# Products that nobody reads in TensorE's idle times around a decoder layer's router chain

## Chip, cores and metric

The kernel runs on 1 core of one Trainium2 chip. The metric is the device time of one execution in microseconds (us); lower is better. TensorE (PE), VectorE (DVE), ScalarE (ACT), GpSimd (POOL) and SyncE (SP) each run their own program and meet at semaphores.

## What is computed

One decoder layer over 8 rows (batch entries) of 256 tokens and 128 features. Each row goes through three blocks, each followed by a residual sum and a layer norm:

```python
x = _layernorm(x + _L0_attn_ref(x, ...))            # 64 heads (4 branches x 16), softplus scores, sinks
x = _layernorm(x + _L0_xattn_ref(x, ctx_1024, ...)) # 16 query heads over 1601 context positions, ternary weights
x = _layernorm(x + _L0_ffn_ref(x, ...))             # a shared expert and 8 routed ones

# the router inside the third block
logits = x @ gate_w.T
top_id = jnp.argmax(logits, axis=-1)
score = jax.nn.sigmoid(jnp.max(logits, axis=-1))
xs = x * score[:, None]
```

Each expert is `silu(x @ wg.T) * (x @ wu.T) @ wd.T` with 256 hidden features.

## The kernel before

Rows are software-pipelined by hand. While the first attention of row i runs (`attention1(i)`), the engines also finish an earlier row, b = i - 3: its output projection after the second attention, its second layer norm, its router and its experts. The second attention's softmax of row i - 2 and its maxima of row i - 1 come after that, in `between(i)` and `maxima_and_softmax2(i)`. There is no scheduler: each engine's program is written out in order, and a semaphore counts each hand-over.

The first attention works through its heads in four groups, g = 0 to 3. A group has ten units of scores (`scores(u)`, 512 columns of PSUM each, L928), which ACT turns into softplus (L678); unit u needs the softplus of unit u - 3. POOL masks the causal part (L550), ACT gates (Silu, L693), DVE thresholds (L1504, 16 instructions a group), and PE multiplies with the values (L1019). Three units of the next group are computed ahead.

In group 0 of row i (i from 3 on) the other row's chain to the router is laid between these. On DVE it stands ahead of the group's thresholds: normalise, quantise, OQB (L1643). PE, having done the scores of the group and three ahead, waits for OQB and transposes it (`tail(b, 5)`, L844), ACT copies it to OQT, PE multiplies with the output weights (`tail(b, 7)`, y2, L1190), DVE makes the residual and the layer norm X (L1646 to L1346), PE transposes X (`route(b, 0)`), ACT copies X2T, PE makes the logits (`route(b, 2)`, L1121). DVE then has eight thresholds, the router's steps (L1684 on), four thresholds, and CR, the router's weights (L1698). In group 1 PE does its scores and then spreads CR over the partitions (`spread_inputs`, L1075: 24 products of 128 columns here), DVE multiplies with X2T to XE (L1655), and the experts begin with the gate product of expert 0 (L1081).

`tail_banks(b)` names the PSUM banks of the chain: MISC and S[1], or MISC twice for one row. S[0] is free from the last softmax of row i - 3's second attention until the spread. MT is what ACT copies last (L792) before the next row's first attention starts; OUT is a finished row's output (DVE, L1346). The lines of the profile are those of this kernel; the changed one is 2 to 12 lines longer at the same places.

Of the kernel before, what the change touches and what calls it, by code (L numbers as in the profile page):

```python
# [63 lines left out]
WINDOW = {0: {}, 1: {3: 0}, 2: {0: 1, 2: 2, 3: 3}, 3: {0: 4, 2: 5, 3: 6}}  # L64
HIDDEN = {0: {}, 1: {2: 0}, 2: {0: 1, 1: 2, 2: 3}, 3: {0: 4, 1: 5, 2: 6}}
AHEAD = 3
NAT_AT = {5: 0, 7: 1}
QB = 64
HEAD = 5 * BR * QB
# [53 lines left out]
def head_at(p):  # L123

    return p // 4 * 4 + (0, 2, 1, 3)[p % 4]


def at(name, b, k):

    return b * PER[name] + k  # L130
# [29 lines left out]
def build(nc, x, ctx_t, wqA, wqB, wkA, wkB, wv, bqA, bqB, bkA, bkB, bv, sinks, vnull, wo, wob,  # L160
          w2q, w2kv, w2o, gamma, beta, gate_w, ffn_g, ffn_u, ffn_d, rope_cos, rope_sin, heads, ident, out):
    ctx = ExitStack()
    with ctx:
        def sb(name, shape, dt=F32):
            return ctx.enter_context(nc.sbuf_tensor(name, shape, dt))
# [18 lines left out]
        WQA, WQB = sb("WQA", [P, BR * P]), sb("WQB", [P, BR * P])  # L184
        WKA, WKB, WV = sb("WKA", [P, P]), sb("WKB", [P, P]), sb("WV", [P, P])
# [98 lines left out]
        S = (SS[:, 0, :], SS[:, 1, :])  # L284
# [5 lines left out]
        def ts(v):  # L290
            return slice(v * P, (v + 1) * P)

        def half(r):
            return slice(64 * r, 64 * r + 64)
# [544 lines left out]
        def _(pe):  # L839
# [44 lines left out]
            def project_context(b, k):  # L884
# [18 lines left out]
                elif k in (9, 10):  # L903
# [4 lines left out]
                    else:  # L908
# [2 lines left out]
                                                      for n in (range(8), range(8, NT))[k - 9]], identH[:]  # L911
                               ).then_inc(sem["kT_ps"], 1)

            def attention1(b):
                pe.wait_ge(sem["kstack"], at("kstack", b, PER["kstack"]))
                pe.wait_ge(sem["qstack"], at("qstack", b, PER["qstack"]))
                if b:
                    pe.wait_ge(sem["kT_sb"], at("kT_sb", b - 1, 2))
                if b >= 2:
                    pe.wait_ge(sem["mx_read"], at("mx_read", b - 2, NPAIR))  # L920
                if b >= 3:
                    pe.wait_ge(sem["sexp"], at("sexp", b - 3, NX))

                def block_scores(u, h, rows, cols, keys, block):

                    r, n = half(h % 2), h // 2
                    q = QS1[r, n, :].rearrange("p (h b t) -> p h b t", h=TH, b=BR)
                    return pe.matmul(Z[u % 3][rows, cols:cols + BR * QB], KS1[r, n, keys],  # L928
                                     q[:, block // 2, :, QB * (block % 2):QB * (block % 2) + QB],
                                     start=True, stop=True)  # L930

                def scores(u):
                    h, k = head_at(u // 5 * 2), u % 5
                    if u >= 3:
                        pe.wait_ge(sem["zsp"], at("zsp", b, u - 2))
                    if k in (0, 3):
                        h += k // 3 * 2
                        for cols, block in ((0, (0, 3)), (256, (2, 3))):
                            for r in range(2):
                                keys = ((0, 128), (128, 192))[cols // 256][r]  # L940
                                last = block_scores(u, h, half(r), cols, slice(keys, keys + QB), block[r])
                    elif k in (1, 4):
                        for c in range(2):
                            last = block_scores(u, h + k // 4 * 2, slice(0, P), 256 * c, slice(0, P), 2 + c)
                    else:
                        for c in range(2):
                            last = block_scores(u, h + 2 * c, slice(0, P), 256 * c, slice(0, P), 1)
                    last.then_inc(sem["z"], 1)

                def ahead(g, n):  # L950
                    if g < NH // 4 - 1:
                        scores(GZ * (g + 1) + n)

                for g in range(NH // 4):
                    for n in range(AHEAD if g else 0, GZ):
                        if g >= 2 and n in NAT_AT:
                            rows_of_heads(b, g - 2, NAT_AT[n])
                        scores(GZ * g + n)
                    experts = list(WINDOW[g].values()) if b >= 3 else []
                    if len(experts) == 3:  # L960
                        gate_product(b - 3, experts[0])
                        ahead(g, 0)
                        up_product(b - 3, experts[0])
                        ahead(g, 1)
                        ahead(g, 2)
                        down(b - 3, experts[0] - 1)
                        gate_product(b - 3, experts[1])
                        values(b, g - 1, 0)
                        values(b, g - 1, 1)
                        up_product(b - 3, experts[1])  # L970
                        down(b - 3, experts[0])
                        gate_product(b - 3, experts[2])
                        values(b, g - 1, 2)
                        up_product(b - 3, experts[2])
                        down(b - 3, experts[1])
                    else:
                        for n in range(AHEAD):
                            ahead(g, n)
                        if b >= 3 and g == 0:
                            tail(b - 3, 5)  # L980
                            tail(b - 3, 7)
                            route(b - 3, 0)
                            route(b - 3, 2)
                        if b >= 3 and g == 1:
                            spread_inputs(b - 3)
                            gate_product(b - 3, 0)
                            up_product(b - 3, 0)
                        if g:
                            for j in range(3):
                                values(b, g - 1, j)  # L990
                for t in range(TH):
                    rows_of_heads(b, NH // 4 - 2, t)
# [31 lines left out]
            def rows_of_heads(b, g, t):  # L1024
                pe.wait_ge(sem["av1_sb"], at("av1_sb", b, g + 1))
                transposes(AVB[t], [O1[:, t, ts(n)] for n in range(BR)], identF[:]).then_inc(sem["nat1"], 1)
# [33 lines left out]
            def spread_inputs(b):  # L1060

                pe.wait_ge(sem["route"], at("route", b, 1))
                if b in (B - 3, B - 2):
                    pe.wait_ge(sem["sexp"], at("sexp", b + 1, NX))
                    pe.wait_ge(sem["nat2_read"], at("nat2_read", b + 1, 2))
                elif b == B - 1:
                    pe.wait_ge(sem["silu"], at("silu", B - 2, E))
                    pe.wait_ge(sem["ln3_var"], at("ln3_var", B - 2, 1))
                for k in range(4):
                    if k == 3:  # L1070
                        pe.wait_ge(sem["xe"], at("xe", b, 1))
                    for e in (2 * k, 2 * k + 1):
                        for t in range(TH):
                            c = T * (e % 2) + P * t
                            last = pe.matmul((S[0], S[1], MISC, S[0])[k][:, c:c + P],  # L1075
                                             CR[:, t, e:e + 1].to_broadcast([P, P]), identF[:], start=True, stop=True)
                    last.then_inc(sem["bc"], 1)
# [35 lines left out]
            def route(b, k):  # L1113

                if k == 0:
                    pe.wait_ge(sem["x2"], at("x2", b, 1))
                    transposes(tail_banks(b)[0], [X2_[:, b % 2, t, :] for t in range(TH)], identF[:]).then_inc(sem["x2T_ps"], 1)
                elif k == 2:
                    pe.wait_ge(sem["x2T_sb"], at("x2T_sb", b, 1))
                    for t in range(TH):  # L1120
                        last = pe.matmul(tail_banks(b)[0][:, 8 * t:8 * t + 8], X2T[:, ts(t)], GW[:], start=True, stop=True)  # L1121
                    last.then_inc(sem["logits"], 1)
# [56 lines left out]
            def tail(b, k):  # L1179

                if k == 5:
                    pe.wait_ge(sem["oq"], at("oq", b, 1))
                    if b == B - 2:
                        pe.wait_ge(sem["mx_read"], at("mx_read", B - 1, NPAIR))
                    transposes(tail_banks(b)[0][:].bitcast(BF16), [OQB[:, t, :] for t in range(TH)], identB[:]
                               ).then_inc(sem["oqT_ps"], 1)
                elif k == 7:
                    pe.wait_ge(sem["oqT_sb"], at("oqT_sb", b, 1))
                    for t in range(TH):
                        last = pe.matmul(tail_banks(b)[1][:, ts(t)], OQT[:, ts(t)], W2T[:, 2, :], start=True, stop=True)  # L1190
                    last.then_inc(sem["y2"], 1)
# [662 lines left out]
```

## Time and profile before

| | us |
|---|---|
| median of 3 runs | 1749.6 |
| lowest, highest | 1745.33, 1765.74 |
| the profiled execution | 1763.08 |
| its span, first to last instruction | 1760.5 |
| mean granted TensorE clock in it | 0.832 of full |

The profile is one execution. Busy times are per engine. [...] An f32 product is recorded as two matmuls, so a count of records of f32 is twice that of products. A timeline row merges neighbouring instructions of one kind; the brackets at its end give the engine's idle time before it and what ended that.

### The profile page before, as it was taken

Reading aid. Unit: us, or ns where it says so; the run is one execution under the profiler, and the core shown is the slowest. Engines: PE = TensorE matmul, PEld = TensorE weight load, DVE = VectorE, ACT = ScalarE, POOL = GpSimd, SP = SyncE. Lnnn points to the kernel's source line nnn. Section 1 sums busy time; section 2 is a strip of 40 time slices with the busy share of each in tenths; the row PEclk is TensorE's granted clock in tenths of the full one; section 3 lists DMA queues with packets and bytes.
Section 4 is the critical chain, followed back from the end, with each engine's and each line's share of the span. In section 5 each row is a group of like instructions: output and inputs, shape, how many; then the busy total and the mean of one; then the engine's idle time right before and its main releaser. Section 6 shows DMA issues by size and latency. Waiting matters only on the chain. (4 is left out here: it accounts for less than half of the span.)

```text
span 1760.5 us, 23659 instructions
## 1 busy us (share of the span) xinstructions
PE 1321.9 (75%) x8861; PEld 585.5 (33%) x8861; DVE 1225.3 (70%) x2230; ACT 972.7 (55%) x1505; POOL 490.0 (28%) x574
## 2 busy tenths in 40 slices
PE   3275566667886988698868988798869882787878
PEld 1023223123223632354215522462235320116157
DVE  4284377957878788788779887977888782673133
ACT  0370660084677557764677467746776672472831
POOL 6143443151414231431324231414043101000000
PEclk9966566555996899689887999698969996698999
DMA  5101200220112001200120011101120001000000
GB/s 167 57 1 39 90 12 6 80 57 1 36 49 58 1 9 76 61 1 8 63 61 15 1 55 50 41 1 34 50 59 1 9 11 39 1 1 5 1 1 7
DMA packets 35410, 57.85 MB, mean 33 GB/s; under 512 B 2984, under 2 KB 27056, under 8 KB 33376
## 3 DMA queue, kind: packets, MB, share of 16 engines
q1 hardware_dynamic: 35296, 56.35, 9.9%
q8 instruction: 69, 1.13, 0.3%
q14 instruction: 45, 0.37, 0.1%
HBM read 42.78 MB, written 13.57 MB: 32 GB/s over the span
## 5 line engine op out<-in xcount | busy, mean ns | idle before, releaser
L752 ACT ACTIVATE PRB<-SS 128x512 f32<-128x512 f32 (+1 forms) x728 | 398.6, 596 | 218.2 <-PE SS L1146 217.7
L1588 DVE TENSOR_REDUCE PRB<-ZP 128x2 f32<-128x802 f32 x296 | 292.4, 988 | 100.9 <-PE ZP L1130 100.4
L1504 DVE SCALAR_TENSOR_TENSOR PRB<-PRB,SINKS 128x320 f32<-128x320 f32 x512 | 291.5, 636 | 86.0 <-ACT PRB L693 85.7
L1146 PE MATMUL SS<-QS,KS 64*128 64x512 bf16 x780 | 238.7, 403 | 91.5 <-ACT PRB L752 51.4
L550 POOL TENSOR_SCALAR_AFFINE_SELECT PRB<-PRB 64x512 f32<-64x512 f32 x256 | 188.7, 737 | 217.8 <-ACT PRB L678 202.3
L1588 DVE TENSOR_REDUCE PRB<-ZMA 128x2 f32<-128x802 f32 x216 | 213.4, 988 | 47.0 <-PE ZMA L1130 46.4
L1159 PE MATMUL ZMA<-PRB,V 128*9 128x512 f32 (+1 forms) x1664 | 230.9, 632 | 0.7 <-ACT PRB L744 0.6
L928 PE MATMUL ZP<-QS,KS 64*64 64x256 bf16 (+1 forms) x592 | 114.3, 378 | 69.7 <-ACT PRB L678 42.7
L678 ACT ACTIVATE PRB<-ZP 128x512 f32<-128x512 f32 x216 | 122.8, 607 | 67.0 <-PE ZP L928 66.1
L693 ACT ACTIVATE PRB<-PRB 128x1280 f32<-128x1280 f32 x128 | 154.3, 1260 | 3.3 <-POOL PRB L550 3.0
L1146 PEld LDWEIGHTS SS<-QS,KS 64*128 64x128 f16 x780 | 61.1, 96 | 266.3 <-ACT PRB L752 196.5
L1130 PE MATMUL ZP<-KS,QS 64*128 64x401 f16 x592 | 126.8, 373 | 24.0 <-DVE PRB L1588 23.5
L1019 PE MATMUL ZMA<-PRB,V 64*9 64x256 f32 (+1 forms) x1792 | 140.5, 453 | 3.4 <-DVE PR L1551 3.4
L720 ACT ACTIVATE PR<-SS 128x512 f32<-128x512 f32 x72 | 42.8, 594 | 176.1 <-PE SS L1081 176.1
L543 POOL TENSOR_TENSOR LST<-LST,NHALF 128x2 f32<-128x2 f32 x24 | 16.7, 697 | 339.2 <-DVE LST L1340 339.2
L1664 DVE TENSOR_TENSOR PR<-SS,PR 128x512 f32<-128x512 f32 x72 | 49.6, 688 | 82.6 <-PE SS L1081 47.8
L1130 PE MATMUL ZMA<-KS,QS 64*128 64x401 f16 x432 | 88.4, 370 | 17.6 <-DVE PRB L1588 17.5
L844 PE MATMUL ZMA<-identF,PR 128*128 128x128 f32 x320 | 60.1, 335 | 37.8 <-DVE PR L1533 33.1
L1081 PE MATMUL SS<-XE,FG 128*128 128x256 f32 x256 | 75.0, 419 | 6.3 <-ACT PR L720 6.3
L928 PEld LDWEIGHTS ZP<-QS,KS 64*64 64x64 f16 (+1 forms) x592 | 33.6, 119 | 137.6 <-ACT PRB L678 91.0
L1108 PE MATMUL MISC<-FD,PR 128*128 128x128 f32 x576 | 79.3, 282 | 0.0
L1108 PEld LDWEIGHTS MISC<-FD,PR 128*128 128x128 f32 x576 | 77.1, 197 | 5.1 <-issue 1.5
(240 smaller groups left out, 1836.3 us busy)
## 6 DMA issues: line engine op xcount, KB each, us to landing
QS<-q_scr SPq DMA_DIRECT2D x32, 384.0 KB
CIN<-in_ctx_t SPq DMA_DIRECT2D x8, 768.0 KB
q_scr<-PRB SPq DMA_DIRECT2D x8, 768.0 KB, 3.5
KS<-k_scr SPq DMA_DIRECT2D x16, 312.0 KB
k_scr<-KT SPq DMA_DIRECT2D x8, 416.0 KB, 2.5
KS<-k_scr SPq DMA_DIRECT2D x16, 208.0 KB
KS<-k_scr SPq DMA_DIRECT2D x32, 96.0 KB
KS<-k_scr SPq DMA_DIRECT2D x16, 104.0 KB
```

The lines of the kernel that those rows point to most:

```text
L550: pool.affine_select(out=own, in_=own, compare_op=ALU.is_ge, fill=0.0, base=0, pattern=[[0, 2 * BR], [1, QB]], channel_multiplier=-1).then ...
L678: act.activation(dst, src, ACT.Softplus, scale=ZSCALE).then_inc(sem["zsp"], 1)
L693: act.activation(v, v, ACT.Silu, scale=GATE).then_inc(sem["gated"], 1)
L752: act.activation(PR2[0:n, u % 8, :], S[u % 2][0:n, :], ACT.Exp).then_inc(sem["sexp"], 1)
L928: return pe.matmul(Z[u % 3][rows, cols:cols + BR * QB], KS1[r, n, keys], q[:, block // 2, :, QB * (block % 2):QB * (block % 2) + QB], star ...
L1019: return pe.matmul(dst, V1[rows, v, h, :], PRB[rows, h % 8, col:col + 256].rearrange("p (b t) -> p b t", b=BR), start=(unit, r) in (("U0", ...
L1108: last = pe.matmul(MISC[:, ts(t)], HT[:, e % 2, c * T + t * P:c * T + (t + 1) * P], FD[:, e, c, :], start=(e == 0 and t == 0 and c == 0), ...
L1130: last = pe.matmul(bank2[:, r, 0:MCOLS], QS2[half(r), b % 2, n, g, ts(t)], KS2[half(r), b % 2, n, CHUNKS[c]:CHUNKS[c] + MCOLS], start=True ...
L1146: pe.matmul(bank[0:n, :], KS2[half(kv % 2), b % 2, kv // 2, n4 * P:n4 * P + n], QS2[half(kv % 2), b % 2, kv // 2, :, :].rearrange("p g t - ...
L1159: last = pe.matmul(ACC[32 * c:32 * c + DH + 1, :], V2[0:n, b % 3, n4, 4 * q + c, :], PR2[0:n, (4 * g4 + c) % 8, :], start=n4 == 0, stop=n4 ...
L1504: ins = dve.scalar_tensor_tensor(out=v, in0=v, scalar=SINKS[:, NH * br + h:NH * br + h + 1], in1=v, op0=ALU.is_ge, op1=ALU.mult)
L1588: dve.tensor_reduce(out=MPAIR.rearrange("p t (r x) c -> p t r x c", r=2)[:, t, :, 2 * n + g, c], in_=bank2[:, :, 0:MCOLS], axis=AX.X, op=A ...
```

## The change

In rows 3 to 7 PE gets products of two constant weight tiles, WKA as the stationary and WQA (512 columns, f32) as the moving operand, into the free bank S[0]. Nobody reads them, they wait for nothing and count no semaphore; the next real use of the bank overwrites them.

```diff
 AHEAD = 3
+STEADY_SCORES = {(0, 3): 2, (1, 3): 1}
+TAIL_GAP, ROUTE_GAP, SPREAD_GAP = 5, 6, 1
 NAT_AT = {5: 0, 7: 1}
...
+            def keep_busy(n, bank):
+
+                for _ in range(n):
+                    pe.matmul(bank, WKA[:], WQA[:], start=True, stop=True)
+
...
                             rows_of_heads(b, g - 2, NAT_AT[n])
+                        if b >= 3:
+                            keep_busy(STEADY_SCORES.get((g, n), 0), S[0])
                         scores(GZ * g + n)
...
                         if b >= 3 and g == 0:
+                            keep_busy(TAIL_GAP, S[0])
                             tail(b - 3, 5)
                             tail(b - 3, 7)
+                            keep_busy(ROUTE_GAP, S[0])
                             route(b - 3, 0)
                             route(b - 3, 2)
                         if b >= 3 and g == 1:
+                            keep_busy(SPREAD_GAP, S[0])
                             spread_inputs(b - 3)
```

On PE, at the end of group 0's scores in row 3, the order was this (ZP and ZMA are the banks of the scores, OQB the quantised attention output, X the normalised row, GW the router's weights):

```order
476 L928 MATMUL ZP<-QS,KS 128x256 x2
477 L844 MATMUL MISC<-identB,OQB 128x128 x2
478 L1190 MATMUL SS<-W2T,OQT 128x128 x2
479 L844 MATMUL MISC<-identF,X 128x128 x2
480 L1121 MATMUL MISC<-GW,X2T 128x8 x2
481 L928 MATMUL ZP<-QS,KS 64x256 x4
```

and in the changed kernel, same engine and place:

```order
477 L935 MATMUL ZP<-QS,KS 128x256 x2
478 L919 MATMUL SS<-WQA,WKA 128x512 x5
479 L846 MATMUL MISC<-identB,OQB 128x128 x2
480 L1202 MATMUL SS<-W2T,OQT 128x128 x2
481 L919 MATMUL SS<-WQA,WKA 128x512 x6
482 L846 MATMUL MISC<-identF,X 128x128 x2
483 L1133 MATMUL MISC<-GW,X2T 128x8 x2
484 L919 MATMUL SS<-WQA,WKA 128x512
485 L935 MATMUL ZP<-QS,KS 64x256 x4
```

Five products now stand ahead of the transposes of OQB, six ahead of those of X, one ahead of group 1's first own unit of scores; nothing else changed places. On PE, at the start of group 0 of row 3:

```order
465 L935 MATMUL ZP<-QS,KS 64x256 x4
466 L935 MATMUL ZP<-QS,KS 128x256 x2
467 L935 MATMUL ZMA<-QS,KS 128x256 x2
468 L919 MATMUL SS<-WQA,WKA 128x512 x2
469 L935 MATMUL ZP<-QS,KS 64x256 x4
```

Two products stand between the third and the fourth unit of scores. The other engines' orders are the same as before.

## Rows read from the trace of the kernel before

**Rows 1.** The page: span, and busy time of each engine
```profile
span 1760.5 us, 23659 instructions
PE 1321.9 (75%) x8861; PEld 585.5 (33%) x8861; DVE 1225.3 (70%) x2230; ACT 972.7 (55%) x1505; POOL 490.0 (28%) x574
```

**Rows 2.** Busy time by stretch: us, then PE, PEld, DVE, ACT, POOL, PEclk, DMA
```profile
530.60:557.90 27.30, 16.97 (x84) 8.84 (x85) 22.45 (x48) 23.35 (x32) 16.24 (x22) 0.50 0.30 82
...
909.50:936.80 27.30, 16.93 (x83) 9.42 (x84) 22.96 (x49) 22.39 (x30) 15.84 (x21) 0.50 0.30 81
...
947.10:953.90 6.80, 6.80 (x25) 3.46 (x26) 6.66 (x12) 5.75 (x8) 6.00 (x8) 0.50 0.00 0
...
568.20:581.80 13.60, 13.60 (x53) 7.51 (x55) 12.06 (x21) 8.58 (x12) 7.25 (x9) 0.50 0.01 2
...
1134.80:1141.60 6.80, 6.80 (x25) 3.64 (x24) 6.66 (x12) 5.87 (x9) 6.11 (x8) 0.50 0.01 2
...
925.30:930.50 5.20, 5.20 (x28) 1.75 (x28) 4.99 (x13) 5.18 (x10) 3.94 (x6) 0.50 0.17 61
...
943.70:947.10 3.40, 2.28 (x27) 0.88 (x16) 3.40 (x6) 2.56 (x5) 1.06 (x2) 1.00 0.00 0
```

**Rows 3.** Timeline of PE, row 5, first group: start, us, what, idle before
```profile
908.46 0.88 PE L928 MATMUL ZP<-QS,KS 64*64 64x256 bf16 x6 [1.50 <-ACT PRB L678]
...
913.02 0.63 PE L928 MATMUL ZP<-QS,KS 64*128 64x256 bf16 x2
917.06 0.39 PE L844 MATMUL MISC<-identB,OQB 128*128 128x128 bf16 x2 [3.41 <-DVE OQB L1643]
917.93 0.40 PE L1190 MATMUL SS<-W2T,OQT 128*128 128x128 bf16 x2 [0.48 <-ACT OQT L734]
922.20 0.69 PE L844 MATMUL MISC<-identF,X 128*128 128x128 f32 x2 [3.88 <-DVE X L1346]
923.37 1.02 PE L1121 MATMUL MISC<-GW,X2T 128*128 128x8 f32 x4 [0.47 <-ACT X2T L728]
925.27 0.63 PE L928 MATMUL ZP<-QS,KS 64*64 64x256 bf16 x4 [0.89 <-ACT PRB L678]
...
931.85 3.78 PE L1075 MATMUL SS<-identF,CR 128*128 128x128 f32 x16 [1.25 <-DVE CR L1698]
```

**Rows 4.** Timeline of DVE, row 5, same stretch
```profile
916.37 0.63 DVE L1643 TENSOR_SCALAR OQB<-QSQ 128x256 bf16<-128x256 f32 x1
...
921.42 0.73 DVE L1346 TENSOR_SCALAR X<-RES,BA,LST 128x128 f32<-128x128 f32 x2 [0.88 <-POOL LST L543]
922.06 3.78 DVE L1504 SCALAR_TENSOR_TENSOR PRB<-PRB,SINKS 128x320 f32<-128x320 f32 x8
925.77 0.16 DVE L1684 COPY LG<-MISC 128x16 f32<-128x16 f32 x1
...
931.31 0.48 DVE L1698 TENSOR_TENSOR CR<-LG,LM 128x16 f32<-128x16 f32 x1
931.72 4.13 DVE L1504 SCALAR_TENSOR_TENSOR PRB<-PRB,SINKS 128x320 f32<-128x320 f32 x4
...
938.08 0.69 DVE L1655 TENSOR_TENSOR XE<-SS,X2T 128x512 f32<-128x512 f32 x1 [0.20 <-PE SS L1075]
```

**Rows 5.** Timeline of PE: f32 products of 256 columns at the full clock
```profile
969.95 1.03 PE L1081 MATMUL SS<-XE,FU 128*128 128x256 f32 x4
970.81 1.05 PE L1108 MATMUL MISC<-FD,PR 128*128 128x128 f32 x8
```

**Rows 6.** Timelines of ACT and DVE: MT and OUT of rows 3 and 5
```profile
528.17 0.38 ACT L792 ACTIVATE MT<-ZMA 48x256 bf16<-48x256 bf16 x1 [0.97 <-PE ZMA L844]
...
645.58 0.72 DVE L1346 TENSOR_SCALAR OUT<-RES,BA,LST 128x128 f32<-128x128 f32 x2
...
906.12 0.38 ACT L792 ACTIVATE MT<-ZMA 48x256 bf16<-48x256 bf16 x1 [0.97 <-PE ZMA L844]
...
1020.75 0.72 DVE L1346 TENSOR_SCALAR OUT<-RES,BA,LST 128x128 f32<-128x128 f32 x2
```

## The prediction

> **What bounds the kernel now.** I read the page's head first: PE is busy 75% of a span of 1760.5 us and DVE 70%, so no engine is full over the whole run, and what counts is which wait ends last in the stretch that the change touches [rows 1]. That stretch is the first group of heads of rows 3 to 7, five times. Second, I asked for busy time by stretch, to see where TensorE's clock is at its lower level. Every one of the five rows has one long stretch at 1.2 GHz, 27.3 us, and the rows are alike (first and third of the five shown), and a second one later, 13.6 us in rows 3 and 4 (one shown) and 6.8 us in rows 5 to 7 (two shown) [rows 2]. Third, I read the timelines of PE and DVE through row 5 [rows 3, 4]. The reader should see a chain passed between DVE, PE and ACT while PE is idle: OQB is written at 917.0, transposed at 917.06, the product y2 ends at 918.33, DVE then makes X until 922.15, PE transposes it at 922.20 and has the logits at 924.39. DVE is the engine of this chain. From 921.42 it never stops for more than 0.2 us: thresholds until 925.8, the router's small steps, thresholds again, CR at 931.79, thresholds, and the last XE, which waits 0.20 us for PE and ends at 938.77 [rows 4]. So the long half-clock stretch costs the kernel almost nothing today. The logits end at 924.39 and DVE takes them at 925.77, 1.4 us later; the scores of group 1 are paced by ACT; only the spread of the router's weights (24 products from 931.85) costs DVE some 0.3 us.
>
> **The change, part by part.** It removes and moves nothing; no wait or semaphore is added, and DVE, ACT, POOL and SP keep their instructions. PE gets 15 products a row, 75 in all: 2 before the fourth unit of scores, 5 ahead of the transposes of OQB, 6 ahead of the transposes of X, 1 in group 1's scores, 1 ahead of the spread. They wait for nothing, so they start as soon as PE reaches them, and everything later on PE queues behind them.
>
> Price of one product (128x512 f32): not in the trace. Two of 128x256 f32 take 0.86 us from start to start at the full clock (969.95 to 970.81), so 0.43 for 256 columns and 0.86 for 512 [rows 5]. From above: 8 products of 128 columns took 3.78 us at the half clock, 0.47 each, so 1.89 for 512 columns, 0.95 at full [rows 3]. I take 0.88 at full and 1.76 at half, nearer to the row of the larger product.
>
> Two products at the fourth unit: PE idles 1.50 us there until 908.46 [rows 3]; 2 x 0.88 = 1.76 from 906.96 ends at 908.7, 0.25 late, and ACT still has two units in hand. Cost nothing.
>
> Which clock the next five meet is the choice on which the sum rests. Three rows speak. At 925.3 to 930.5 PE is busy 5.20 of 5.20 us with scores and the clock stays at 1.2 GHz; at 943.7 to 947.1 it is busy 2.28 of 3.40 us at 2.4 GHz, mostly with scores, and the clock falls right after [rows 2]. The 24 f32 products from 931.85 are followed by 2.4 GHz from 936.8, 5 us after their start [rows 3], the end of the long stretch [rows 2]. So scores alone neither raise the clock nor hold it, and dense f32 products raise it. Behind the two new products there are again 4.6 us of scores alone (908.7 to about 913.4). I expect the clock to fall there still in four rows of five, only later, and the five products to start at 1.2 GHz and to lift it after about 2.7 us. Both numbers are choices: the row bounds the second between 0 and 5 us and I take the middle, since part of the 5 may have passed before the products could count; of the first I only know that 4.6 us of scores are longer than the 3.4 us of [rows 2] before the fall.
>
> Five products: scores end at 913.02 + 0.63 = 913.65 at half clock, so say 913.5. 2.7 us at half are 1.5 products, the other 3.5 take 3.05 at full: 5.75 us, end 919.25. OQB is there at 917.0, so PE is 2.25 us late. The transposes and y2 (0.39 and 0.40 us at half) become about 0.1 shorter each, leaving 2.0. If the clock holds: 5 x 0.88 = 4.4, end 917.8 from 913.4, 0.8 late, less 0.2, 0.6. If it stays at half: 8.8, end 922.4, 5.4 late. Taken: 2.0 in four rows, 0.6 in one.
>
> Six products: from the end of y2 to X there are 922.15 - 918.33 = 3.8 us, and 6 x 0.88 = 5.3 by then at the full clock, so X waits 1.5 us for PE. But the same clock shortens the transposes and the logits (0.69 and 1.02 us at half) by about 0.8, and the logits have 1.4 us of cover, the eight thresholds of 3.78 us [rows 4]. Cost nothing beyond the shift already counted; without that cover, 0.7. If the clock were still at half: 6 x 1.76 = 10.6, 6.8 late, 5.4 of it past the cover.
>
> One product in group 1: the scores there wait 0.89 us for ACT, which itself starts later because it copies X2T later. Nothing. One product ahead of the spread: PE idles 1.25 us there [rows 3]. Nothing, 0.9 at worst. The spread runs at the full clock: 0.3 us saved a row.
>
> Sum: (4 x 2.0 + 0.6)/5 = 1.7, less 0.3 saved at the spread and plus 0.2 for the last product in part of the rows, 1.6 us a row. From there the row is bound by DVE and PE in turn (947.1 to 953.9 has PE busy 6.80 and DVE 6.66 of 6.8 us [rows 2]), so a late group 0 moves the rest of the row. 5 x 1.6 = 8 us. The profiled execution took 1763.1 us and would take 1771; it lies 13.5 above the median of the runs, 1749.6, so the median goes to about 1758.
>
> The second low stretch. No product is put near it. What it costs can be read: from the end of MT to the end of OUT row 3 takes 646.30 - 528.55 = 117.75 us and row 5 takes 1021.47 - 906.50 = 114.97 [rows 6]; row 3 has 6.8 us more at half clock, so 2.8/6.8 = 0.41 us for each. All five, 47.7 us (13.6 + 13.7 + 3 x 6.8), hold 19.6 us. A shift of a microsecond or two may shorten or lengthen each, say +-6 us over the run; I take 0.
>
> [...]
>
> **Rivals.**
> A, the clock also holds later. If the products carry 2.4 GHz through group 1 and the second low stretches vanish, 19.6 us are gained and 5 x 0.3 lost: -18, median 1732. For it: those stretches do depend on small shifts (13.6 against 6.8 us). Against it: the scores that precede the fall stay as they are. A part of this, -3 to -10, is likelier than all.
> B, slower. The products keep PE late and the clock does not rise under them: 5.4 + 5.4 = 10.8 us a row, +54, median 1803. The place is OQB's and X's transposes. It passes 2% (35 us) when a row loses 7 us, that is when the clock is at half for both blocks. Against it: f32 products of the same kind lifted the clock in all five rows.
> C, no effect: the clock holds throughout group 0 and each block ends within its gap, 0 to +3 us, median 1751.
> D, the low clock was worth its half after all: -68 us, median 1682. Against it, the 1.4 us of cover and DVE's full row.
>
> **How the numbers follow.** The forecast, +3 to +15, has 0.57; A, whole or in part, 0.25; C 0.10; B 0.05; D 0.03. A measurement of this kernel can tell about 2% from no change. Faster by over 2% is D alone, 0.03; slower by over 2% is B with an unlucky tail of the forecast, 0.06; the rest, 0.91, is within 2%. The range takes A down to about half its gain and the forecast up with 0.95 us a product and 5 us to lift the clock (+3.4 us a row, +17), and runs that lay 20 us apart: 1740 to 1776.
>
> **What would show it.** After: 75 products of 128x512 at some 0.9 us each; the 27.3 us stretches gone or cut to one or two short ones around the scores; y2 1 to 3 us later after MT than 11.8 us; PE busy, no longer idle, just ahead of the transposes of OQB and of X; the last XE 1 to 3 us later after MT than 32.3 us; the logits no longer before DVE is free by 1.4 us. Wrong if XE ends no later than before, if the row from MT to OUT is shorter than 114 us, or if the products run at 1.8 us each.

## The result: 1737.0 us, ratio 0.9925

| | before | changed |
|---|---|---|
| median, lowest to highest (14 runs each), us | 1749.45, 1740.13 to 1765.74 | 1736.97, 1734.92 to 1739.21 |
| profiled execution, its span, us | 1763.08, 1760.5 | 1734.92, 1733.1 |
| mean granted clock in it | 0.832 | 0.877 |

The ratio is 0.9925 with a 95% interval of 0.9903 to 0.9948: 13 us faster in the median of the runs. One of the twelve runs of e15 below took 1881 us at a granted clock of 0.69 (the other eleven had 0.83 to 0.84), in a slower state of the chip, and is left out of its median and ratio. I had forecast 1758 and a range of 1740 to 1776, so the sign was wrong and the time lies 3 us below the range. What came is rival A, in part. Two of the signs that I had named as showing me wrong are there: XE ends no later than before, and a row takes less than 114 us from MT to OUT.

PEclk in the rows is the mean granted clock of TensorE in a stretch, as a share of its full speed. The traces give this share, not a figure in GHz: where the prediction and the expectation of e1 write 2.4 GHz, read a PEclk of 1.00, the full clock, and for 1.2 GHz one of 0.50, half clock. Measured in the kernel before, four records of 128x256 f32 (L1081) last 1.03 us at 1.00 (969.95, [rows 5]) and 2.07 us at 0.50 (574.97, in the second low stretch of row 3).

The head of the page of the changed kernel answers to [rows 1]:

```profile
span 1733.1 us, 23959 instructions
PE 1344.5 (78%) x9011; PEld 594.2 (34%) x9011; DVE 1217.0 (70%) x2230; ACT 970.9 (56%) x1505; POOL 491.0 (28%) x574
```

150 records more on PE are the 75 products, two for each. PE is busy 22.6 us longer and the span is 27.4 us shorter (1733.1 against 1760.5 us).

Busy time by stretch of the changed kernel, to be held against [rows 2]: row 3's first group, the second low stretch of row 3, row 4 from its first group on, then row 5 (us, PE, PEld, DVE, ACT, POOL, PEclk, DMA share, GB/s):

```profile
528.90:554.10 25.20, 22.43 (x100) 8.88 (x98) 19.45 (x51) 20.16 (x30) 14.12 (x19) 1.00 0.34 90
554.10:557.50 3.40, 3.40 (x15) 2.88 (x14) 3.40 (x5) 3.39 (x4) 3.17 (x4) 0.50 0.08 20
...
567.80:581.40 13.60, 13.44 (x49) 8.01 (x50) 12.55 (x22) 9.05 (x12) 7.72 (x9) 0.50 0.01 2
...
745.20:837.40 92.20, 82.01 (x660) 46.52 (x659) 79.89 (x159) 53.54 (x83) 30.20 (x36) 1.00 0.02 6
...
922.80:926.20 3.40, 3.40 (x14) 2.81 (x13) 3.40 (x5) 3.39 (x4) 3.14 (x4) 0.51 0.10 25
...
936.40:946.60 10.20, 9.92 (x86) 5.71 (x90) 10.06 (x18) 9.71 (x15) 7.59 (x9) 1.00 0.01 2
```

The reader should see two things. The first stretch at half clock is down from 27.3 us to 3.4 in every row: the clock holds through group 0, scores included. And the second low stretch, which no product touches, is gone in row 4 (92.2 us without a break) and in row 5, where 936.4 to 946.6 is now at the full clock. It is left in row 3 alone: 13.7 us in all against 47.7.

The timeline of PE through row 5 answers to [rows 3]:

```profile
898.01 1.98 PE L919 MATMUL SS<-WQA,WKA 128*128 128x512 f32 x4
...
904.31 4.56 PE L919 MATMUL SS<-WQA,WKA 128*128 128x512 f32 x10
908.71 0.27 PE L846 MATMUL MISC<-identB,OQB 128*128 128x128 bf16 x2
909.46 0.29 PE L1202 MATMUL SS<-W2T,OQT 128*128 128x128 bf16 x2 [0.48 <-ACT OQT L736]
909.58 5.37 PE L919 MATMUL SS<-WQA,WKA 128*128 128x512 f32 x12
914.79 0.38 PE L846 MATMUL MISC<-identF,X 128*128 128x128 f32 x2
915.64 0.61 PE L1133 MATMUL MISC<-GW,X2T 128*128 128x8 f32 x4 [0.47 <-ACT X2T L730]
...
922.28 1.64 PE L919 MATMUL SS<-WQA,WKA 128*128 128x512 f32 x2
923.72 3.12 PE L1087 MATMUL SS<-identF,CR 128*128 128x128 f32 x16
```

The timeline of DVE answers to [rows 4]:

```profile
907.47 0.63 DVE L1655 TENSOR_SCALAR OQB<-QSQ 128x256 bf16<-128x256 f32 x1
...
912.83 0.73 DVE L1358 TENSOR_SCALAR X<-RES,BA,LST 128x128 f32<-128x128 f32 x2 [0.88 <-POOL LST L545]
913.48 3.78 DVE L1516 SCALAR_TENSOR_TENSOR PRB<-PRB,SINKS 128x320 f32<-128x320 f32 x8
917.18 0.17 DVE L1696 COPY LG<-MISC 128x16 f32<-128x16 f32 x1
...
922.31 0.48 DVE L1710 TENSOR_TENSOR CR<-LG,LM 128x16 f32<-128x16 f32 x1
...
928.66 0.69 DVE L1667 TENSOR_TENSOR XE<-SS,X2T 128x512 f32<-128x512 f32 x1 [0.20 <-PE SS L1087]
```

The ends of MT (ACT) and of OUT (DVE) in row 5 answer to [rows 6]:

```profile
897.24 0.38 ACT L794 ACTIVATE MT<-ZMA 48x256 bf16<-48x256 bf16 x1 [0.97 <-PE ZMA L846]
...
1008.56 0.72 DVE L1358 TENSOR_SCALAR OUT<-RES,BA,LST 128x128 f32<-128x128 f32 x2
```

Counted from the end of MT (897.62), row 5 compares like this; the other four changed rows are alike within 0.2 us up to XE:

| us after MT, row 5 | before | changed |
|---|---|---|
| y2 ends | 11.83 | 12.12 |
| transposes of X start | 15.71 | 17.17 |
| logits end | 17.89 | 18.63 |
| CR ends | 25.30 | 25.17 |
| last XE ends | 32.28 | 31.73 |
| OUT ends | 114.97 | 111.66 |
| next MT ends | 187.46 | 180.94 |

PE is late by 1.46 us at X and by 0.74 at the logits, and DVE does not notice: it copies the logits when its thresholds are done, 0.93 us after they are there (917.18 against 916.25). So the gain arises behind XE. From MT to OUT the five rows took 117.75, 117.69, 114.98, 115.11 and 109.97 us, and take 117.45, 111.65, 111.66, 111.67 and 106.50: 16.6 us less. From OUT to the next MT they gain 5.7 more, and behind the five rows the rest of the run is about 5.5 us shorter.

The 5.7 us have a cause of the same kind. Behind OUT four of the five rows before had a third stretch at half clock, 3.4 to 10.2 us a row. In row 4 it was 10.2 us long and is 3.4 now:

```profile
844.70:854.90 10.20, 9.74 (x43) 2.07 (x43) 5.41 (x7) 6.11 (x11) 5.15 (x6) 0.50 0.25 88
...
837.40:840.80 3.40, 3.19 (x18) 1.11 (x16) 3.40 (x5) 1.43 (x3) 3.26 (x3) 0.50 0.00 0
```

The first line is of the kernel before, the second of the changed one. From OUT to the next MT, rows 4 to 6 took 72.5 us each, with 10.2 us of it in all, and take 69.3, with 3.4. Row 7 went the other way, from none and 68.1 us to 10.2 and 71.8.

The profile of before was a long execution, so 27.4 us overstates the gain; the runs say 13.

### The profile page after: what moved, and what is told of

The parts are those of the page before. It is cut to its first block and busy times, and to the rows that moved or that the text cites. A ratio compares the mean times of both kernels' runs of the same rounds, so it can differ in the third digit from the quotient of the medians.

```text
span 1733.1 us, 23959 instructions
## 1 busy us (share of the span) xinstructions
PE 1344.5 (78%) x9011; PEld 594.2 (34%) x9011; DVE 1217.0 (70%) x2230; ACT 970.9 (56%) x1505; POOL 491.0 (28%) x574
## 5 line engine op out<-in xcount | busy, mean ns | idle before, releaser
L1516 DVE SCALAR_TENSOR_TENSOR PRB<-PRB,SINKS 128x320 f32<-128x320 f32 x512 | 283.6, 621 | 85.5 <-ACT PRB L695 85.2
L1171 PE MATMUL ZMA<-PRB,V 128*9 128x512 f32 (+1 forms) x1664 | 225.4, 618 | 0.7 <-ACT PRB L746 0.6
L935 PE MATMUL ZP<-QS,KS 64*64 64x256 bf16 (+1 forms) x592 | 100.0, 330 | 62.3 <-ACT PRB L680 31.0
L1093 PE MATMUL SS<-XE,FG 128*128 128x256 f32 x256 | 71.5, 403 | 6.3 <-ACT PR L722 6.3
L680 ACT ACTIVATE PRB<-ZMA 128x512 f32<-128x512 f32 x104 | 63.6, 611 | 22.1 <-PE ZMA L1031 11.8
```

What stands on the lines that cost most here:

```text
L680: act.activation(dst, src, ACT.Softplus, scale=ZSCALE).then_inc(sem["zsp"], 1)
L1171: last = pe.matmul(ACC[32 * c:32 * c + DH + 1, :], V2[0:n, b % 3, n4, 4 * q + c, :], PR2[0:n, (4 * g4 + c) % 8, :], start=n4 == 0, stop=n4 ...
L1516: ins = dve.scalar_tensor_tensor(out=v, in0=v, scalar=SINKS[:, NH * br + h:NH * br + h + 1], in1=v, op0=ALU.is_ge, op1=ALU.mult)
```

## The experiments

Two questions: what do the blocks do in group 0, and what took the second low stretch away? Edits are against the changed kernel unless a line says otherwise. "Low" is time at half clock (PEclk 0.50); positions are us after the end of MT.

### The blocks

**e1_few_rows**: the same products over 32 of the 128 rows of the array.

```diff
-                    pe.matmul(bank, WKA[:], WQA[:], start=True, stop=True)
+                    pe.matmul(bank, WKA[0:32, :], WQA[0:32, :], start=True, stop=True)
```

> The 15 products a row keep their place, their count and their 512 columns, but read 32 of the 128 rows of the array. Theory A (full-array products keep the clock at 2.4 GHz; occupied time alone does not): the long stretches at half clock in rows 3 to 7 stay 20 us or longer each, the products run at 1.7 us where the clock is low, and PE is late for OQB and X; the kernel is slower than before, ratio 1.005 to 1.03. Theory B (what counts is that PE is occupied and the later work is shifted): the stretches vanish as in the changed kernel, ratio 0.990 to 0.995. Output is unchanged.

Measured 1823.9 us, ratio 1.0415 [1.0374, 1.0455]. Row 4, busy time by stretch:

```profile
730.30:771.20 40.90, 39.88 (x108) 17.57 (x107) 21.34 (x48) 22.32 (x30) 15.42 (x21) 0.50 0.19 53
```

and its PE timeline:

```profile
734.06 8.90 PE L919 MATMUL SS<-WQA,WKA 32*128 32x512 f32 x10
...
744.09 10.60 PE L919 MATMUL SS<-WQA,WKA 32*128 32x512 f32 x12
```

PE is busy 39.88 of 40.9 us and its clock stays at 0.50. The blocks last 8.9 and 10.6 us, the last XE ends at +46.1 and a row takes 201.4 us. Theory A holds, with a larger loss than it gave. This is what rival B describes, in another kernel than the one it was meant for: 73 us, where I had priced it at 54.

**e2_blocks_only**: five and six stay, the single ones and the pair go.

```diff
-STEADY_SCORES = {(0, 3): 2, (1, 3): 1}
-TAIL_GAP, ROUTE_GAP, SPREAD_GAP = 5, 6, 1
+STEADY_SCORES = {}
+TAIL_GAP, ROUTE_GAP, SPREAD_GAP = 5, 6, 0
```

> Only the blocks of 5 and 6 products stay; the 2 in group 0's scores, the 1 in group 1's and the 1 ahead of the spread go. Theory A: the clock falls in group 0's scores as before (2 to 3 us after MT), the block of five starts at half clock and lifts it, y2 ends 1 to 3 us later after MT than 11.8; the later part of the row may still gain; ratio 0.990 to 1.003. Theory C (the blocks alone give the whole gain, the single products nothing): ratio 0.990 to 0.995 and the same row period, 181 us.

Measured 1763.98, ratio 1.0075 [1.0049, 1.0102]. Row 3 by stretch:

```profile
527.80:538.10 10.30, 10.30 (x34) 3.77 (x35) 6.37 (x14) 5.55 (x10) 6.98 (x11) 0.50 0.54 125
...
568.80:579.00 10.20, 10.20 (x39) 5.38 (x36) 10.06 (x17) 8.19 (x10) 6.69 (x9) 0.50 0.01 2
```

and the PE timeline of row 5:

```profile
909.32 6.64 PE L919 MATMUL SS<-WQA,WKA 128*128 128x512 f32 x10
915.80 0.28 PE L846 MATMUL MISC<-identB,OQB 128*128 128x128 bf16 x2
...
916.67 5.37 PE L919 MATMUL SS<-WQA,WKA 128*128 128x512 f32 x12
```

The clock falls in the scores and the block of five starts low: 6.64 us (I had said 5.75), y2 at +14.7 to +15.1, XE at +34.3 to +35.0, 2 to 3 us late. The changed kernel has the pair at the fourth unit ahead of its blocks and is spared this loss in most rows; e17 below takes away the pair alone and has the same early fall.

**e3_no_blocks**: no blocks, 2 + 1 + 1 stay.

```diff
-TAIL_GAP, ROUTE_GAP, SPREAD_GAP = 5, 6, 1
+TAIL_GAP, ROUTE_GAP, SPREAD_GAP = 0, 0, 1
```

> The blocks of 5 and 6 go, the 2, 1 and 1 single products stay. Theory A: the clock falls in PE's wait for OQB at the latest and stays low to the spread; the kernel is as before, ratio 0.995 to 1.002. If the single products carry the gain: ratio 0.990 to 0.995. If it is the late part of the row that counts (a product ahead of the spread raises the clock sooner and changes where the second low stretch falls), the second stretch is shorter though the first is long.

Measured 1730.87, ratio 0.9888 [0.9851, 0.9926]. Group 0 is low for 20.5 to 24 us again, no row has a second low stretch, and rows 4 to 6 take 180.92 to 180.96 us, as in the changed kernel (180.94 to 180.96). So the long stretch costs nothing that shows, and the blocks do not bring the gain.

**e4_before_again**: the kernel before once more.

> The kernel before once more, unchanged, for a second profile. Theory A says the time of the kernel before depends on how long the second and third low stretches of a row turn out: where the mean granted clock is higher than 0.832 the time is lower than 1763, and the stretches after 35 us past MT are shorter than the 47.7 us of the first profile; the long first stretch stays 24 to 31 us in each of the five rows.

1746.48, span 1744.0. The second stretch is 10.2, 13.7, 6.8, 10.2 and 0 us long in rows 3 to 7, where the first profile had 13.6, 13.7, 6.8, 6.8 and 6.8. Row 7 by stretch:

```profile
1268.60:1295.90 27.30, 16.29 (x80) 8.18 (x81) 22.02 (x49) 23.49 (x34) 16.30 (x23) 0.50 0.30 81
1296.00:1440.00 144.00, 124.04 (x984) 54.50 (x982) 121.21 (x203) 94.17 (x156) 27.54 (x35) 1.00 0.02 7
```

So the kernel before, too, sometimes goes without the second stretch after a whole first one. Each profile below is one execution and need not lie at the median of its runs: that of e7 took 1761.9 us, with a median of 1750.7.

### One product at a time

**e5_spread_only** (`STEADY_SCORES = {}`, the gaps `0, 0, 1`):

> Only the one product ahead of the spread stays, in rows 3 to 7. Theory D (the gain is the second low stretch of each row, and the single product ahead of the spread decides whether it comes): ratio 0.985 to 0.993, rows of 181 us, first stretch as long as before. Theory E (the two products in group 0's scores are what counts, as they move the start of the low stretch): ratio 0.996 to 1.003 and rows of 185 to 190 us. Cost side for both: PE reaches the spread up to 1.6 us after CR, XE ends 0 to 0.6 us later.

1745.05, ratio 0.9965 [0.9934, 0.9997]. Second stretch in rows 3 and 4 (13.7 and 6.8 us), none in 5 to 7. Theory D, by which this product alone brings the gain, fails.

**e6_scores0_only** (`{(0, 3): 2}`, gaps `0, 0, 0`):

> Only the two products in group 0's scores stay. Theory D: ratio 0.996 to 1.003, the second stretch comes as in the kernel before. Theory E: ratio 0.985 to 0.993. Both: the clock falls 5 to 8 us after MT in place of 2 to 3, and y2, X and CR end when they did before.

1747.51, 0.9972 [0.9945, 0.9998]. Second stretch in rows 3 to 6; y2, CR and XE where they were. The gain is not in the pair either.

**e7_group1_only** (`{(1, 3): 1}`, gaps `0, 0, 0`):

> Only the one product in group 1's scores stays. Theories D and E: nothing, ratio 0.997 to 1.003. If this one alone gives 0.990 or less, both fall, and any product in the row would do, which points to a shift of the work against the moments at which the clock can change.

1750.74, 1.0011 [0.9978, 1.0044]. Second stretch in all five rows; row 7 by stretch:

```profile
1318.30:1332.00 13.70, 13.63 (x50) 8.00 (x50) 12.55 (x22) 8.96 (x12) 7.44 (x9) 0.50 0.01 2
```

**e8_group2_only** (`{(2, 4): 1}`, gaps `0, 0, 0`: one product, behind XE, ahead of the scores in which the clock falls):

> None of the change's products; instead one product of the same kind in group 2's scores (before the fifth unit), which is where PE stands when the second low stretch begins, 38 to 41 us after MT. If that stretch is what the kernel before loses: it vanishes in rows 3 to 7, rows take 181 to 183 us although PE gets 0.9 us more work where it is nearly full, ratio 0.985 to 0.992, with the first stretch unchanged. If it is not: ratio 1.000 to 1.004.

1736.46, 0.9912 [0.9883, 0.9942]. Row 3 by stretch:

```profile
528.20:555.50 27.30, 16.96 (x84) 8.82 (x85) 22.44 (x48) 23.36 (x32) 16.25 (x22) 0.50 0.30 81
555.60:647.70 92.10, 82.29 (x656) 46.12 (x656) 80.13 (x160) 51.83 (x81) 29.06 (x35) 1.00 0.02 5
```

The first stretch is whole and the second gone, in all five rows. Five products aimed at the second stretch alone bring as much as the 75.

**e9_few_rows_singles** (e3 with products over 32 rows of the array):

> The four single products of e3 (2 in group 0's scores, 1 in group 1's, 1 ahead of the spread), at the same places and of the same 512 columns, but reading 32 of the array's 128 rows. PE is late at the spread by as much as in e3 (26.8 us after MT) or more. Theory F (the single products help because they put the later work of the row later against the moments at which the clock changes): ratio 0.985 to 0.993, as e3. Theory A (they help because full-array work holds or raises the clock): ratio 0.996 to 1.005, second stretches as in the kernel before.

1767.52, 1.0083 [1.0054, 1.0112]. XE ends at +33.1 to +34.4 and every row has the second stretch, as theory A said; the time is longer than either theory gave. It does not refute theory F: the first stretch ends later too in row 3, and, counted as in the table below, no row comes under 7.28 us.

### Combinations

**e10_group1_spread**:

```diff
-STEADY_SCORES = {(0, 3): 2, (1, 3): 1}
-TAIL_GAP, ROUTE_GAP, SPREAD_GAP = 5, 6, 1
+STEADY_SCORES = {(1, 3): 1}
+TAIL_GAP, ROUTE_GAP, SPREAD_GAP = 0, 0, 1
```

> Only the product in group 1's scores and the one ahead of the spread stay: alone each gave next to nothing (ratio 1.0011 and 0.9965). Theory G (these two together make PE reach the spread 1.5 us later and give e3 its gain): ratio 0.986 to 0.992. Theory E (the two in group 0's scores are needed too): ratio 0.994 to 1.000.

1728.91, ratio 0.9868 [0.9840, 0.9897]: the fastest of all, with 10 products instead of 75. Rows 3 and 5 by stretch:

```profile
530.60:557.90 27.30, 19.11 (x83) 8.68 (x80) 22.52 (x49) 22.71 (x32) 16.29 (x22) 0.50 0.31 83
557.90:649.90 92.00, 81.81 (x657) 46.31 (x656) 80.07 (x159) 52.53 (x82) 28.92 (x35) 1.00 0.02 5
...
892.40:919.60 27.20, 18.31 (x78) 7.87 (x79) 21.91 (x49) 22.70 (x33) 16.33 (x23) 0.50 0.30 81
919.70:1073.20 153.50, 133.38 (x1035) 60.89 (x1033) 130.22 (x226) 98.29 (x163) 42.94 (x49) 1.00 0.08 28
```

and row 3's PE and XE in the timelines (MT ends at 528.47):

```profile
553.47 2.07 PE L919 MATMUL SS<-WQA,WKA 128*128 128x512 f32 x2
555.34 3.16 PE L1087 MATMUL SS<-identF,CR 128*128 128x128 f32 x16
...
560.32 0.69 DVE L1667 TENSOR_TENSOR XE<-SS,X2T 128x512 f32<-128x512 f32 x1 [0.20 <-PE SS L1087]
```

All 27.3 low us of group 0 are there in every row, and the rows behind row 3 are as short as those of the changed kernel; the only low time from behind group 0 to the next MT is 3.4 us in row 3, at +121.6, and rows 4 to 7 have none (153.5 us at 1.00 in row 5). The times from one MT to the next are 181.81, 180.95, 180.91, 180.91 and 174.93 us. PE comes to the spread 1.5 us later than before, and XE ends at +32.55 instead of +31.97.

**e11_singles_group2** (e3 with `(2, 4): 1` added):

> e3 and the product in group 2's scores of e8 together. If both act through the second low stretch, the gains do not add: nothing is left for the second to remove, and it costs its own 0 to 0.9 us a row: ratio 0.985 to 0.992, rows of 181 to 182 us. If they act apart: ratio 0.978 to 0.983.

1739.34, 0.992 [0.989, 0.995]. No second stretch in any row. Row 4 takes 185.1 us and row 5 182.5, and the trace shows where: the third stretch, behind OUT, is 10.2 us in row 4 and 3.4 in row 5, and from OUT to the next MT they take 72.6 and 70.1 us against 68.9 in rows without it. The extra product adds nothing to e3 (0.9888).

**e12_after_again**: the changed kernel once more.

> The changed kernel once more, for a second profile. If its narrow spread (1734.9 to 1739.2 in 14 runs) means that each run takes the same path, this profile has one row with a second low stretch and four without, and a time of 1735 to 1739; if it is a mixture, the number of such rows differs by one or more.

1741.78, span 1740.1. Row 3 by stretch:

```profile
533.80:540.60 6.80, 6.80 (x15) 2.58 (x16) 3.60 (x9) 2.12 (x3) 5.15 (x8) 0.50 0.69 145
...
554.40:561.20 6.80, 6.73 (x27) 4.51 (x27) 5.66 (x9) 6.77 (x8) 6.15 (x7) 0.50 0.10 27
...
571.40:585.10 13.70, 13.70 (x50) 7.85 (x50) 12.30 (x21) 8.78 (x12) 7.49 (x9) 0.50 0.01 2
```

Here the clock does fall in row 3's scores: y2 at +15.02, XE at +35.63, the row takes 190.43 us. Row 4 has it weaker (y2 +13.68, 182.51 us); rows 5 to 7 are as in the first profile. The loss that I forecast for four rows of five exists, in two rows of this execution, which at 1741.78 us lies above all 14 runs of the result.

### Is it the product, or that XE comes later?

In e10 the two products do two things: they are work for PE, and they move XE. The next four add to the kernel before a DVE instruction that no one reads, and no product.

**e13_dve_delay**, ahead of the first XE:

```diff
+        IDLE = sb("IDLE", [P, 400])
...
+                if b < B - 3:
+                    dve.tensor_tensor(IDLE[:], WQA[:, 0:400], WQA[:, 0:400], ALU.add)
```

> The kernel before with no product added; instead DVE does one addition nobody reads (128x400 f32, 0.4 to 0.6 us) just ahead of the first XE of rows 3 to 7. PE gets nothing. So far every row in which the second stretch came had its possible beginning (10.2 us after the end of the first stretch) 7.14 us or more after the last XE, and every row without it 7.10 or less. Theory F (only this distance counts): XE ends 0.4 to 0.6 us later, the distance in row 3 falls from 7.6 to 7.1 or 7.2, and if it passes under 7.1 the stretch is gone there and in most later rows: ratio 0.985 to 0.993 although work was only added. Theory A (PE's activity ahead of the stretch is what counts): ratio 1.000 to 1.003.

1752.6, 0.9998 [0.9963, 1.0032]. XE at +32.4, in row 3 0.4 us later than before; the second stretch comes in rows 3, 4 and 7 and not in 5 and 6. Row 3:

```profile
567.90:581.50 13.60, 13.59 (x50) 8.00 (x50) 12.42 (x21) 8.90 (x12) 7.61 (x9) 0.50 0.01 2
```

**e14_dve_delay_small** (128 columns, 0.28 us):

> As e13 with an addition of 128 columns (0.2 to 0.3 us). Theory F: the distance in row 3 falls to 7.3 or 7.4, above 7.14: the stretch stays in row 3, later rows as chance has it, ratio 0.995 to 1.002. If it is as fast as e13, the distance is not what decides.

1756.48, 1.0019 [0.9986, 1.0052]. Second stretch in all rows. This run decides nothing: DVE waits 0.20 us for PE ahead of the last XE, the 0.28 us are lost in such waits, and XE in row 3 ends at +31.47, no later than in a row that starts alike without the addition (e15, row 6: +31.48).

**e15_dve_late** (400 columns, behind the last XE):

> As e13, but the addition of 400 columns stands behind the last XE in DVE's order. The last XE, and with it PE's products and values, do not move. Theory F: the second stretches stay as in the kernel before, ratio 0.998 to 1.003. If it is as fast as e13, any DVE work would do.

1755.4, 1.0032 [0.9999, 1.0065]. Second stretch in rows 3 to 6; XE of row 3 at +31.87. DVE work at this place, 0.56 us of it, does not take the stretch away.

**e16_dve_delay_700** (400 and 200 columns ahead of the first XE):

> As e13, with a second addition of 200 columns behind the first, some 0.7 us in all (e13's one addition made XE only 0.4 us later and left row 3 at 7.28 us, above the 7.14 at which all stretches so far came). Theory F: XE ends 32.6 to 32.7 us after MT in row 3, the distance is 6.9 to 7.0, the second stretch is gone in row 3 and in most later rows, ratio 0.985 to 0.993, with no product on PE. Theory A (it takes PE's activity): ratio 1.000 to 1.004.

1746.3, 0.9974 [0.9947, 1.0000]. Rows 3 and 5 by stretch:

```profile
530.20:557.40 27.20, 16.90 (x85) 8.84 (x82) 22.48 (x49) 23.23 (x32) 16.20 (x22) 0.50 0.31 83
557.50:649.60 92.10, 81.36 (x652) 45.69 (x651) 80.60 (x161) 51.72 (x81) 28.89 (x35) 1.00 0.02 5
...
936.30:943.20 6.90, 6.90 (x26) 3.67 (x24) 6.76 (x12) 6.03 (x9) 6.27 (x8) 0.51 0.00 0
```

and the timeline of DVE in row 3:

```profile
557.30 0.56 DVE L1655 TENSOR_TENSOR IDLE<-WQA 128x400 f32<-128x400 f32 x1
557.79 0.35 DVE L1656 TENSOR_TENSOR IDLE<-WQA 128x200 f32<-128x200 f32 x1
...
559.99 0.69 DVE L1659 TENSOR_TENSOR XE<-SS,X2T 128x512 f32<-128x512 f32 x1
```

No product was added, XE ends 0.7 us later, and row 3's second stretch is gone, as in e10. It is gone in rows 4 and 6 too. The kernel gains little from it, and the ratio that theory F promised (0.985 to 0.993) did not come: rows 5 and 7 have the second stretch for 6.8 us, and rows 4 and 6 have a third one of 10.2 us at +124.

**e17_no_scores0** (the changed kernel without the pair, `{(1, 3): 1}`):

> The changed kernel without the 2 products in group 0's scores: e10 plus the blocks of 5 and 6. The clock falls early in group 0 and the block of five starts at half clock. If my price of the blocks holds (1.9 us a row on y2 and XE) and the later XE does not bring the second stretches back: ratio 0.992 to 0.998. If it brings them back as in e2: 1.002 to 1.010. If the two products are idle ballast: 0.9925, as the changed kernel.

1747.9, 0.9987 [0.9960, 1.0014]. XE at +33.5 to +35.7; row 3 has 13.7 us of second stretch, the others none, and rows take 190.5, 184.1, 182.7, 184.3 and 180.8 us. Beside e10 (0.9868), which differs by the blocks alone, the blocks cost 0.0119 of 1750, about 21 us. With the pair ahead of them they cost less: the changed kernel (0.9925) beside e3 (0.9888) makes 6.5 us, and those two intervals overlap.

### When the second stretch comes

The second stretch, when it comes, begins 10.2 us after the end of the first. I took that moment in every row, also where nothing came, and subtracted the end of the last XE, behind which PE has the experts' products. The difference is how long before that moment the experts' products could start. Samples, in us after the run's start:

| kernel, row | first ends | moment | XE ends | difference | second stretch |
|---|---|---|---|---|---|
| before, 5 | 936.8 | 947.1 | 938.8 | 8.29 | 6.8 |
| before, 3 | 557.9 | 568.2 | 560.5 | 7.67 | 13.7 |
| e12, 3 | 561.1 | 571.4 | 564.0 | 7.43 | 13.7 |
| e13, 3 | 557.6 | 567.9 | 560.6 | 7.28 | 13.7 |
| changed, 3 | 557.5 | 567.8 | 560.6 | 7.14 | 13.7 |
| changed, 4 | 745.3 | 755.5 | 748.4 | 7.10 | none |
| e10, 3 | 557.9 | 568.1 | 561.0 | 7.10 | none |
| e16, 3 | 557.4 | 567.7 | 560.7 | 7.04 | none |
| e4, 7 | 1295.9 | 1306.1 | 1299.4 | 6.72 | none |

The 17 profiles without a product in group 2 have 85 such rows. The difference is 7.14 to 8.68 in 51 of them and the second stretch came in all 51, 13.7 us long where the difference was smallest and 6.8 where it was largest. It is 5.1 to 7.10 in the other 34; it came in none of these but one (e5, row 4, where it began 13.7 us after the first; the expectation of e13 had left that row out). This is an order that the rows show, not a law of the chip: the limit was read off finished profiles, and only one row without the stretch, row 3 of e16, was foretold by it. If it holds, it says why the same edit acts in one row and not in the next, as less than a tenth of a microsecond (7.14 against 7.10) then decides over 13.7 us at half clock.

## Why the prediction was wrong

**The bound and the cover: right.** The first low stretch costs nothing that shows (e10 and e3 keep 20 to 27 us of it and are the fastest), and D fell. D's 68 us was an estimate of mine, the five stretches of 27.3 us counted at half their length; no run shows that worth, and e10 keeps all five at ratio 0.9868. The product: five take 4.40 us at the full clock, from their start to that of the transposes behind them, 0.88 each as said. X's transposes are 1.46 us late (1.5 said) and hidden by the thresholds as said.

**The clock in group 0: wrong.** "I expect the clock to fall there still in four rows of five": it held in all five of the first profile and in three of five in e12. Where it falls (e2, e12, e17) y2 is 1.9 to 3.3 us late (2.0 said) and XE 1.2 to 3.7. The size was near, somewhat low (the block of five took 6.64 us in e2 where I had 5.75); how often it is paid was wrong. Held, the spread and the last product leave XE 0.55 us earlier than before in row 5, and the term of +1.6 us a row is about 0. That 4.6 us of scores alone are longer than the 3.4 us of [rows 2] was no evidence: with the pair ahead of them the clock stayed up across them in eight of the ten profiled rows.

**The second low stretch: the step that set the sign.** "A shift of a microsecond or two may shorten or lengthen each, say +-6 us over the run; I take 0." The price per us was near: 34 us fewer at 0.41 make 14.0, and from MT to OUT 16.6 were gained. Wrong was to put the term at nothing, and to bound it by 6 us where whole stretches can go. Small edits move it both ways: the second stretches of a profile add up to 47.7 and 40.9 us before, to 13.7 in the changed kernel and to 0 in e3 and e10, but to 58.0 in e7 and 54.6 in e14. The third stretch, behind OUT, stood in neither the sum nor a rival; it is the 5.7 us. A large gain is possible because short rows repeat: the shortest take 180.9 us, and the next mostly does too (180.95, 180.94 and 180.96 in the changed kernel, 180.95 and twice 180.91 in e10, but 180.85 and then 182.52 in e5), while in the kernel before a row with the second stretch takes 185 to 190 and the one after it often differs. My argument against A, "the scores that precede the fall stay as they are", was answered by the changed kernel with 92.2 us at the full clock across the same scores.

**What took it away.** For row 3, where the first low stretch starts at +2.1 us in all of them: before, e13 and e16 leave 7.67, 7.28 and 7.04 us between XE's end and the moment, with nothing added but DVE work, and only the last is without the stretch. So a later XE is enough, with no product on PE; this rests on one execution of each, and e16's 0.91 us of DVE work behind XE was not tried (e15 put only 0.56 there). A product on PE can do it too: e8's rows have a difference of 7.29 to 8.27 us, with which every row of the other profiles has the stretch, and are without it. In the changed kernel the first stretch ends 0.7 to 2.2 us earlier after MT and XE 0.2 to 0.7 us earlier, which sets the difference at 7.10 in row 4. Argued only: that this is what removed it there, and why later rows stay there. Open: what makes the third stretch come, whose length sets the long rows of e11 and e16, and why the changed kernel's 14 runs lie within 4.3 us when those of before spread over 26. Periods that repeat would explain the last, but only two executions of each were profiled.

**Which parts pay.** Group 1's product and the one at the spread together (e10); alone, they do 1.0011 and 0.9965. The blocks and the pair together cost 10 us against e10, whose interval does not touch the changed kernel's. The blocks are what costs, and the pair only softens it: without blocks, with it (e3) is 0.9888, without it (e10) 0.9868, the same within their intervals.

## What to carry to other kernels

Before you raise TensorE's clock in a low stretch, ask which engine waits for PE in it: here 27.3 us a row were free, and 6.8 to 13.7 us later in the row cost 0.41 us per us. List every low stretch of every row, and in a second execution too; where their lengths differ from row to row, a shift of less than a microsecond ahead may remove them (0.7 us in row 3 of e16) or not (0.4 us in e13), so do not price that at zero: aim a single product at it (five of them: 0.9912) and compare with a run that adds no product and only moves the work in time (e16). Filling a gap with more work than it holds costs most where the clock is low: five products, up to the start of the transposes behind them, took 4.40 us at the full clock (changed kernel, row 5) and 8.83 at half clock (e1, row 4).

## What the runs showed of the hardware

- PE was busy 39.88 of 40.9 us and its clock stayed at 0.50 (e1), 19.5 us of it the two blocks of f32 products over 32 rows. With 128 rows at the same places the clock was at 1.00 for 25.2 us (changed kernel, row 3).
- With 0.91 us of DVE work (0.56 + 0.35) added ahead of XE, row 3 had no second stretch (e16), where the kernel before had one of 13.7 us at half clock; rows 5 and 7 of e16 kept theirs, 6.8 us each.
- The same program on the same data took 1740 to 1766 us. Two profiles of it have 47.7 and 40.9 us of second stretch, 34.1 and 6.8 us of third, and spans of 1760.5 and 1744.0 us.
- Rows 3 to 6 take 72.4 to 72.6 us from OUT to the next MT where a third stretch is 10.2 us long (before, e11, e16) and 68.9 where there is none (e3, e10).
